# An audio block's rotary attention: the pair swap by copies of channel halves in place of swapped projections

**Profiler page.** One profiled execution on the slowest core, in us unless ns is written; L12 is line 12 of the kernel. 1 busy time (PEld: TensorE's weight loads), 2 busy tenths in 40 slices (PEclk: granted clock), 3 DMA queues, 4 the chain that ended last, 5 costly groups with the idle time before them and its releaser, 6 DMA issues.

```text
span 730.4 us, 19168 instructions
## 1 busy us (share of the span) xinstructions
PE 637.5 (87%) x6890; PEld 549.0 (75%) x6890; DVE 579.2 (79%) x1133; ACT 470.2 (64%) x927; POOL 430.6 (59%) x333
## 2 busy tenths in 40 slices
PE   4777969989799779873999999799999999999982
PEld 3455656766576468762999999698999999999982
DVE  0869859989887868980788888588999989999973
ACT  1234435664335367772888888587888888888870
POOL 0111112111166766787888688068888888888883
PEclk9899989999899989995999999899999999999996
DMA  7704626463423124112444444244444433222121
GB/s 284 264 0 137 199 85 221 138 219 122 136 78 100 39 60 129 50 38 66 108 129 126 122 130 114 77 119 120 131 127 127 106 103 81 52 61 65 49 67 49
DMA packets 108144, 80.87 MB, mean 111 GB/s; under 512 B 20178, under 2 KB 103442, under 8 KB 107797
## 3 DMA queue, kind: packets, MB, share of 16 engines
q1 hardware_dynamic: 86565, 62.14, 27.7%
q0 software_dynamic: 20480, 16.68, 9.4%
q10 hardware_dynamic: 1008, 0.82, 0.4%
HBM read 41.98 MB, written 37.36 MB: 109 GB/s over the span
## 4 chain that ended last, share of the span: by engine, by line
POOL 40%; PE 25%; issue 15%; DVE 13%; DMA 3%; ACT 3%; POOLq 0%; DVEq 0%; SPq 0%; ACTq 0%
POOL x_slots L450 21%; POOL w L459 17%; DVE flow L1005 2%; PE y_ps L518 2%; PE pre_ps L587 2%; PE y_ps L664 2%; PE y_ps L665 2%; PE y_ps L666 2%; PE pre_ps L650 2%; PE pre_ps L651 2%; PE pre_ps L652 2%; DVE st L973 1%; PE xp_ps L578 1%; DMA w<-y_slots,pos 1%; DVE mx L944 1%
## 5 line engine op out<-in xcount | busy, mean ns | idle before, releaser
L838 ACT ACTIVATE flow<-pre_ps,b,down 128x256 f32<-128x256 f32 (+1 forms) x576 | 277.2, 561 | 36.0 <-DVE flow L1195 12.5
L459 POOL DMA_INDIRECT w<-y_slots,pos x128 | 203.7, 1592 | 59.7 <-issue 38.4
L664 PE MATMUL y_ps<-whi,flow 128*128 (+1 forms) x1152 | 208.5, 224 | 9.5 <-DVE flow L1195 9.4
L450 POOL DMA_INDIRECT x_slots<-w,pos x128 | 185.0, 1445 | 53.6 <-issue 46.7
L665 PE MATMUL y_ps<-wlo,flow 128*128 (+1 forms) x1152 | 206.8, 222 | 0.0
L666 PE MATMUL y_ps<-whi,flow 128*128 (+1 forms) x1152 | 206.6, 222 | 0.0
L1195 DVE SCALAR_TENSOR_TENSOR flow<-flow,up 128x1024 f16<-128x1024 f32 (+1 forms) x144 | 182.3, 1266 | 0.4
L1188 DVE TENSOR_SCALAR flow<-flow,up 128x1024 f16<-128x1024 f32 (+1 forms) x144 | 115.5, 802 | 64.5 <-PE y_ps L666 34.9
L664 PEld LDWEIGHTS y_ps<-whi,flow 128*128 128x128 f16 (+1 forms) x1152 | 135.2, 117 | 16.3 <-DVE flow L1195 10.1
L665 PEld LDWEIGHTS y_ps<-wlo,flow 128*128 128x128 f16 (+1 forms) x1152 | 135.3, 117 | 0.9
L666 PEld LDWEIGHTS y_ps<-whi,flow 128*128 128x128 f16 (+1 forms) x1152 | 135.4, 118 | 0.0
(11 more groups left out here) (160 smaller groups left out, 1108.3 us busy)
## 6 DMA issues: line engine op xcount, KB each, us to landing
x_slots<-zeros SPq DMA_DIRECT2D x40, 256.0 KB, 5.5
xr_in<-x_slots SPq DMA_DIRECT2D x80, 128.0 KB
y_slots<-flow SPq DMA_DIRECT2D x80, 128.0 KB
flow<-in_x SPq DMA_DIRECT2D x12, 750.0 KB, 6.9
w<-in_rw SPq DMA_DIRECT2D x2, 2048.0 KB, 10.9
x_tok<-xsplit SPq DMA_DIRECT2D x16, 250.0 KB
out<-h_all SPq DMA_DIRECT2D x16, 250.0 KB
h_all<-in_x SPq DMA_DIRECT2D x4, 750.0 KB, 8.0
```

Of the source, the lines that this page charges most:

```text
L450: nc.gpsimd.indirect_dma_start(x_slots[h], bass.IndirectOffsetOnAxis(ap=pos[0:T, b, k:k + 1], axis=0), rows_all[0:T, b, :], None).then_inc ...
L459: nc.gpsimd.indirect_dma_start(gat[0:T, g % GBUF, b, k, :], None, y_slots[h], bass.IndirectOffsetOnAxis(ap=pos[0:T, g * GROUP + b, k:k + 1 ...
L664: nc.tensor.matmul(dsts[t], h, hi, start=first and f == 0, stop=False)
L838: last = nc.scalar.activation(gel[:, par, f * TILE:f * TILE + n], pre_ps[:, par, f // 2, (f % 2) * TILE:(f % 2) * TILE + n], ACT.Gelu, bia ...
```

**Old kernel.**

| what | value |
|---|---|
| median of three runs | 731.8 us (731.58 to 739.81) |
| the profiled execution's own time; its span | 732.28 us; 730.4 us |
| mean granted TensorE clock, share of full speed | 0.949 |
| busy: PE, DVE, ACT, POOL | 637.5, 579.2, 470.2, 430.6 us |
| L1005, VectorE rotary product, 64 of them | 728 ns each |
| projections L556 and L557 in step 1, starts on TensorE | 41.83 and 42.67 us |
| L792, ScalarE copy of 125x512 out of PSUM | 597 ns |
| L428 and L432, the two reductions over partitions: GpSimd idle ahead of them | 8.5 and 5.8 us ("issue") |

**Computes.**

```python
h = tok(x, weight, bias)                       # (64, 125, 128)
z = layernorm(h)
k, q, v = z @ Wk + bk, z @ Wq + bq, z @ Wv + bv
def rotate(z):                                 # channel pairs (z0, z1)
    return stack([cos * z0 - sin * z1, sin * z0 + cos * z1])
wei = softplus(where(mask, rotate(k) @ rotate(q).T * C ** -0.5, -inf))
h = h + (wei @ v) @ Wp + bp
t = layernorm(h)
shared = sum over 2 of gelu(t @ sw1 + sb1) @ sw2 + sb2
top_v, top_i = top_k(softmax(t @ gate_w.T + gate_b), 2)
routed = sum over the 2 chosen experts of top_v * (gelu(t @ rw1 + rb1) @ rw2 + rb2)
out = h + shared + routed
```

**Patch.** The host orders the channels of Wq and Wk with the even ones first. The swapped value of a channel is then in the other half of the partitions, so the two swapped projections are dropped: ScalarE copies each half of q and k out of PSUM into the other half's partitions, GpSimd multiplies these by the sines, and VectorE multiplies by cosines and adds. v gets a PSUM bank of its own, and weights times values runs one step later. The split of the bias rows and the high part of the expert weights move to GpSimd; the maxima are joined by a store to DRAM and a load spread over all partitions, and reduced by VectorE. The orders of the stages change, scatters start at step 12 with four a step (in place of step 11 and five), and twelve shared pairs go ahead of the routed ones in place of ten.

```diff
 SJ = B // 2
-SJA = 10
+SJA = 12          # shared expert pairs run ahead of the routed ones
-WGROUPS = 5
-WFIRST = 4
+WGROUPS = 7
+WFIRST = 2
...
-        q_ps, qs_ps = pre_ps[:, 0, 0, :], pre_ps[:, 0, 1, :]
-        k_ps, ks_ps = pre_ps[:, 1, 0, :], pre_ps[:, 1, 1, :]
-        v_ps, pv_ps = q_ps, ks_ps
+        q_ps, v_ps = pre_ps[:, 0, 0, :], pre_ps[:, 0, 1, :]
+        k_ps, pv_ps = pre_ps[:, 1, 0, :], pre_ps[:, 1, 1, :]
...
+# GpSimd
+            def split_biases(i):
+                rest, part, kept = (biasw[:, 4 * n:4 * n + 4, :] for n in range(3))
+                part16 = bias[:]
+                eng.wait_ge(s_folded, 1)
+                link_b(nc.gpsimd.tensor_tensor(rowb[:, 3, :], rowb[:, 3, :], rowb[:, 4, :], ALU.add))
+                link_b(nc.gpsimd.tensor_copy(rest, rowb[:, 0:4, :]))
+                for k in range(BPARTS):
+                    link_b(nc.gpsimd.tensor_copy(part16, rest))
+                    link_b(nc.gpsimd.tensor_copy(part, part16))
+                    link_b(nc.gpsimd.tensor_tensor(rest, rest, part, ALU.subtract))
+                    link_b(nc.gpsimd.tensor_scalar(part, part, ident[0:BPARTS, k:k + 1], None, ALU.mult))
...
+                nc.gpsimd.tensor_copy(bias[:], kept).then_inc(s_bias, 1)
+
+            def spread(n, c):
+                nc.gpsimd.dma_start(maxima[n], mx[:, c]).then_inc(s_mxout[n], 16)
+                eng.wait_ge(s_mxout[n], 16)
+                nc.gpsimd.dma_start(mxrows[n], maxima[n].rearrange("(o p) n -> o p n", o=1).to_broadcast([P, P, c.stop - c.start])
+                                    ).then_inc(s_mxall[n], 16)
...
-            def join_gate(i):
-                eng.wait_ge(s_mx, 1)
-                nc.gpsimd.partition_all_reduce(mxall[:, 3:4], mx[:, 3:4], P, ABSMAX).then_inc(s_mxall, 1)
...
+            def sine(n, g, part):
+                done(eng, s_shift, 2 * g + n + 1)
+                v = rparts[:, part].rearrange("p (b t) -> p b t", t=T)
+                nc.gpsimd.tensor_tensor(v, v, rope[:, part:part + 1, :].to_broadcast([P, GROUP, T]), ALU.mult).then_inc(s_sin, 1)
...
-            first_step = PART_GROUPS[0] + 3
-            per_step = 5
+            first_step = PART_GROUPS[0] + 4
+            per_step = 4
...
-            pipeline([(rstd2, -1), (scatter_four, 0, at(first_step, NG)), (join_gate, 0, at(0)), (join_maxima, 0, at(3)), (rstd1, 2),
-                      (scatter_one, 0, at(first_step, NG))])
-            for n in range((NG + 1 - first_step) * per_step, PART_B[0] * TOP):
+            pipeline([(rstd1, 1), (sine_q, 0), (sine_k, 0), (split_biases, 0, at(-1)), (spread_gate, 0, at(-1)), (scatter_two, 0, at(first_step, NG - 1)),
+                      (rstd2, -1), (w_high, 0, at(WFIRST, WFIRST + WGROUPS - 1)), (spread_maxima, 0, at(1)),
+                      (scatter_more, 0, at(first_step, NG - 1))])
+            for n in range((NG - first_step) * per_step, PART_B[0] * TOP):
                 scatter(n)
...
 # TensorE
             def qk(g):
+                done(eng, s_lnt, g + 1)
+                done(eng, s_cos, 2 * g)
+                nc.tensor.matmul(q_ps[:, 0:GT], wmat[:, 0, :], ln_t, start=True, stop=True).then_inc(s_qk, 1)
+                done(eng, s_shift, 2 * g)
+                nc.tensor.matmul(k_ps[:, 0:GT], wmat[:, 1, :], ln_t, start=True, stop=True).then_inc(s_qk, 1)
...
-                nc.tensor.matmul(q_ps[:, 0:GT], wmat[:, 0, :], ln_t, start=True, stop=True).then_inc(s_qk, 1)
-                done(eng, s_lg, g - 2)
-                nc.tensor.matmul(qs_ps[:, 0:GT], wmat[:, 1, :], ln_t, start=True, stop=True).then_inc(s_qk, 1)
-                nc.tensor.matmul(k_ps[:, 0:GT], wmat[:, 2, :], ln_t, start=True, stop=True).then_inc(s_qk, 1)
-                done(eng, s_h2, g)
-                nc.tensor.matmul(ks_ps[:, 0:GT], wmat[:, 3, :], ln_t, start=True, stop=True).then_inc(s_qk, 1)
...
-            pipeline([(qk, 0), (ranks_early, 0, at(RANK_STEP)), (v_mm, 0), (h_first, 2), (s_mm, 0), (h_rest, 2), (fold_once, 0, at(-2)), (t2, -1), (lg, -2), (t1, 1), (pv, 0)],
-                     last=NG - 1)
+            pipeline([(qk, 0), (ranks_early, 0, at(RANK_STEP)), (pv, -1), (v_mm, 0), (t2, -2), (h_first, 2), (s_mm, 0), (t1, 1), (lg, -2), (h_rest, 2),
+                      (fold_once, 0, at(-2))], last=NG - 1)
...
+# ScalarE
+            def shift(n, g, src, part):
+                done(eng, s_rope, 2 * g - 1 + n if g else 0)
+                for lo, hi in ((0, P // 2), (P // 2, P)):
+                    src_lo = P // 2 - lo
+                    last = nc.scalar.activation(rparts[lo:hi, part], src[src_lo:src_lo + P // 2, 0:GT], ACT.Identity,
+                                                bias=colb[src_lo:src_lo + P // 2, n:n + 1])
+                last.then_inc(s_shift, 1)
...
-            pipeline([(v_out, 0), (ln_out, 1), (softplus_abs, 0), (softplus_log, 0),
-                      (h_out, 2), (ln_t_out, 1), (x_t_out, -1), (logits_out, -2), (w_high, 0, at(WFIRST, WFIRST + WGROUPS - 1))], last=NG - 1)
+            pipeline([(shift_q, 0), (shift_k, 0), (v_out, 0), (ln_out, 1), (x_t_out, -2), (softplus_abs, 0), (softplus_log, 0),
+                      (ln_t_out, 1), (h_out, 2), (logits_out, -2)], last=NG - 1)
...
 # VectorE
-            def rope_part(g, n):
-                done(eng, s_qk, 4 * g + n + 1)
-                src = (q_ps, qs_ps, k_ps, ks_ps)[n]
+            def cosine(g, n, src, part):
+                done(eng, s_rope, 2 * g)
                 nc.vector.scalar_tensor_tensor(
...
+            def cosine_q(g):
+                done(eng, s_shift, 2 * g + 1)
+                cosine(g, 0, q_ps, 0)
...
-            pipeline([(max_gate, 0, at(-1)), (fold_out, 0, at(-1)), (h2_out, -1), (stats2, -1), (rope_q, 0), (moments2, -1), (shift1, 1), (split_biases, 0, at(-1)), (rope_qs, 0), (rope_k, 0),
-                      (gate_scale, 0, at(1)), (scales, 0, at(4)),
-                      (routing_early, 0, at(first, first + 2)), (x_out, -1),
-                      (max_w1, 0, at(0, 1)), (w_low, 0, at(WFIRST + 1, WFIRST + WGROUPS)), (weights, 0), (stats1, 2), (moments1, 2),
-                      (max_w2, 0, at(1, 2)), (routing_late, 0, at(first, first + 2))])
+            pipeline([(max_gate, 0, at(-1)), (fold_out, 0, at(-1)), (stats1, 1), (moments1, 1), (cosine_k, 0), (cosine_q, 0), (shift1, 1), (max_w1, 0, at(-1)), (rope_q, 0), (h2_out, -1), (rope_k, 0), (max_w2, 0, at(0)),
+                      (gate_scale, 0, at(1)), (routing_early, 0, at(first, first + 2)), (scales, 0, at(2)), (stats2, -1), (moments2, -1),
+                      (w_low, 0, at(WFIRST + 1, WFIRST + WGROUPS)), (x_norm, -1), (weights, 0), (x_split, -1), (max_rest, 0, at(0)), (routing_late, 0, at(first, first + 2))])
...
 # host: channels split into even ones, then odd ones
-    swap = np.arange(D).reshape(-1, 2)[:, ::-1].reshape(-1)
+    apart = np.arange(D).reshape(-1, 2).T.reshape(-1)
...
-        "wmat": np.stack([wq, wq[:, swap], wk, wk[:, swap], arr("L0_attn_Wv").T, arr("L0_attn_Wp")], axis=1),
+        "wmat": np.stack([wq[:, apart], wk[:, apart], arr("L0_attn_Wv").T, arr("L0_attn_Wp")], axis=1),
```

More of the change, by code:

```diff
@@ L60, in build @@
     x_tok = nc.dram_tensor("x_tok", [B * T, 2 * D], F16).ap()
+    maxima = [nc.dram_tensor(f"maxima{n}", [P, w], F32).ap() for n, w in enumerate((1, 3))]
     x_slots = [nc.dram_tensor(f"x_slots{h}", [PART_TILES[h] * TILE, 2 * D], F16).ap() for h in range(2)]
@@ L85, in lg_bank @@
         def lg_bank(g):
-            return (qs_ps if g < NG - 2 else t1_ps)[0:T, 0:GROUP * E]
+            return (pv_ps if g < NG - 2 else t1_ps)[0:T, 0:GROUP * E]
         def shared_bank(n):
@@ L95, in rank_banks @@
             n = PART_B[h] * E
-            bank = t2_ps if h == 0 else t1_ps
-            return bank[0:T, 0:n], bank[0:T, n:2 * n]
+            return t1_ps[0:T, 0:n], t1_ps[0:T, n:2 * n]
         wt = sb("wt", [P, CTX, D], F32)
-        wmat = sb("wmat", [P, 6, D], F32)
+        wmat = sb("wmat", [P, 4, D], F32)
         rope = sb("rope", [P, 4, T], F32)
-        colb = sb("colb", [P, 5], F32)
+        colb = sb("colb", [P, 3], F32)
         wvp = sb("wvp", [P, D], F32)
@@ L169, in build @@
         xt_all = sb("xt_all", [P, 2, B * T], F16)
+        x_alt = [xt_all[:, h, B * T - CTX * GT:].bitcast(F32).rearrange("p (c n) -> p c n", c=CTX) for h in range(2)]
         logits_and_second = sb("logits_and_second", [P, B * (E + 1)], F32)
@@ L212, in build @@
         s_zero = [sem(f"part{h}_zeroed") for h in range(2)]
-        s_mx = sem("maxima_taken")
-        s_mxall = sem("maxima_joined")
+        s_mxg, s_mx = sem("gate_maxima_taken"), sem("maxima_taken")
+        s_folded = sem("bias_rows_known")
+        s_mxout, s_mxall = [sem(f"maxima{n}_stored") for n in range(2)], [sem(f"maxima{n}_spread") for n in range(2)]
         s_scale = sem("scales_chain")
@@ L275, in build, with x_columns @@
         N_FIRST, N_SETUP, N_ATT, N_ATT2 = 2, 6, 3, 4
-        ALT = (1, 3, 5, 7)
         RANK_STEP = PART_GROUPS[0] + 3
-        def x_buffer(g):
```

(146 more changed lines are left out.)

79 lines of the change are left out of this document (38 added, 41 removed).

**After the run.** Slower: a run takes 3.3% more time than it did.

| kernel | median | runs | ratio to before, 95% interval |
|---|---|---|---|
| before | 732.14 us | 731.58 to 739.81 | |
| after | 758.26 us | 756.09 to 759.97 | 1.033 (1.0257 to 1.0403), slower |

The account below looks back on a forecast made before the run. The prediction took one long GpSimd chain of scatters and gathers as the bound. Attention ending about 32 us earlier, less 27 us of deferred scatters, plus 2 or 3 us from the gathers, gave 731.8 - 8 = 724 us, range 703 to 745.

Parts of the forecast that it names:

- The end is the end of the scatters plus about 275 us: GpSimd chain: after its 128 scatters come expert tiles, a store and 128 gathers, so the end follows the scatters by about 275 us.
- Steps of 11.7 us: Attention steps: 11.7 us each from 13.1, since two projections and two rotary products go; 15 x 1.4 = 21 us.
- The bias split moves to GpSimd, 10 us later: Start of attention: the bias split, ready on VectorE at 27.0, goes ahead of GpSimd's first sines, an estimated 10 us later.
- Early steps return about 20 us: Early attention steps, slowed by the maxima and two reductions over partitions: they return about 20 us more.
- 14 scatters are pushed behind attention, 27 us: GpSimd's scatters: only 16 fit into attention where 30 did, so 14 x 1.9 = 27 us are pushed behind it.
- -3: End of the kernel: two fewer shared pairs there may give the gathers 2 or 3 us.
- The strongest way to the other side: Longer hand-over through ScalarE and GpSimd keeps steps near 13 us; 14 deferred scatters show, 747 us; any slower outcome got 0.17.

**Why the prediction of a small gain was wrong.**

The prediction was 724 us from 731.8, with a range of 703 to 745; the kernel took 758.26 us, 3.3% slower than before. The main cause is the work that the change gives to GpSimd, the engine whose scatters and gathers set the end. With the sines, the bias split and the high part of the weights taken off GpSimd again and its scatters scheduled as they had been, and the dropped projections left dropped, the kernel took 710.9 us, 3% faster than before.

1. **"The end is the end of the scatters plus about 275 us": held.** It was 268.9 us behind the scatters in the changed kernel and 266.9 to 269.5 us in six variants of it that put back one, three or all four of these moves. The scatters ended at 455.33 us before and at 485.36 us after, so the question was only what delayed them.

2. **"Steps of 11.7 us" in place of 13.1, 21 us in all: this is the step that failed first, and by most.** The sum took 1.5 to 1.7 us a step off VectorE and TensorE, added a step up along projection, ScalarE's copy, sines, scores and softplus to "nearly 11 us" without a row behind it, and put no price on GpSimd's products. From step 4 to step 15 the steps took 13.9 us before and 14.5 us after (steps 4 to 8: 13.3 and 14.6), so that 6.2 us were lost where 21 were to be gained.

   The path of a step had moved. From step 4 to step 8 before, 40.8 of the 53.2 us of the chain lay on TensorE; from step 4 to step 7 after, all 43.9 us lay on VectorE (20.7), GpSimd (11.2) and issue, time for which the profile shows no wait (11.5). With two projections gone and the stages in a new order, the path no longer ran over TensorE, and the next one, VectorE and GpSimd by turns, was longer. On it, VectorE's two products of 0.73 us were gone, but its shift of four elements rose from 0.137 us to 0.96 us in the mean, and its sum of q from 0.680 to 1.421 us: in most steps both end only after a product of GpSimd. That is 1.6 us, more than the products had cost. With the sines back on VectorE, which then does two operations more, the shift took 0.175 us and the sum 0.679 us, steps were 13.7 us apart, and the kernel took 744.6 us. Part of the 1.6 us is a plain wait: the sum of q needs GpSimd's first product, so that VectorE would have stood waiting for it after a quick shift. How much of the gain is the one and how much the other was not separated.

   The Trainium skill, SBUF — State Buffer, section "SBUF: two separate sides", states that VectorE and GpSimd share one pair of ports under an exclusive lock, held for a whole instruction, and that a VectorE operation with two SBUF inputs takes part in it when GpSimd reads SBUF. The trace agrees: in step 8 of the changed kernel the shift, begun under GpSimd's first product, ended with it (166.24 and 166.22 us), and where the sum of q started 0.25 us ahead of GpSimd's second product, the sum kept its 0.68 us and the product took 1.45 us in place of 1.16. An addition of VectorE with one input from PSUM ran wholly under that product in 0.69 us, where it takes 0.68 us in other steps.

3. **The high part of the expert weights was left out of the sum.** It went from ScalarE to GpSimd, two operations of 2.12 us in each of steps 2 to 8; on ScalarE the same piece takes 0.905 us. Under them VectorE's normalisation took 2.09 us in place of 1.11 us. With this alone put back the steps fell from 14.6 to 13.8 us and the kernel took 752.4 us.

4. **"The bias split moves to GpSimd, 10 us later": right in kind, too small.** The split runs there from 20.16 to 38.3 us, 11 us later than before, and then GpSimd waits 7.0 us for the store of the gate's maximum, ahead of the first sines. The sum for k of step 0 came 17.1 us late. With the split back on VectorE it came 7.6 us late, and the kernel took 747.0 us.

5. **"Early steps return about 20 us": 8 us.** The 20 had no row behind it. The lateness of the sum for k fell from 17.1 us at step 0 to 9.1 us at step 4, and by step 8 it was 14.2 us again. Where GpSimd was freed of all four, the same four steps returned 13.2 us.

6. **"14 scatters are pushed behind attention, 27 us": the size was too large, the direction right.** GpSimd's last normalisation factor of attention (one over the standard deviation of each token's row) came 17.0 us later (280.79 against 263.81 us), the scatters' end 30.0 us later, so the deferral cost 13 us. The prediction counted 30 scatters within attention before and 16 after; ahead of that last factor the traces have 25 and 16. So nine were pushed behind it, at 1.45 us each and not 1.9. Part of it was not needed: with scatters from step 11 on, when GpSimd had been idle, the stretch from that factor to the scatters' end was 189.2 us in place of 204.6, the factor came 8.4 us later, and the kernel took 749.6 us.

   The terms as measured: 17.1 us late at step 0, 8 us regained by step 4, 6.2 us lost again by step 15, 1.7 us more to the last factor, 13 us for the deferred scatters, together 30 us, less 6.2 us behind the scatters: 24 us on the span (730.4 to 754.3 us). The predicted terms were +10, -20, -21, +27 and -3.

7. **The strongest way to the other side had the right place and half the reason.** It gave 747 us by a longer hand-over through ScalarE and GpSimd that keeps the steps near 13 us. ScalarE's half copies (43.0 us in all) are also in the kernel of 710.9 us, whose steps were 12.6 us apart, and between steps 4 and 7 of the changed kernel the chain never lies on ScalarE. So ScalarE's part did not hold the steps at 14.6 us. GpSimd's part was real: with the bias split, the weights and the scatters put back and only the sines left on it, the kernel took 727.6 us, and taking the sines off as well brought 16.7 us more. From step 4 to step 8 of the kernel of 710.9 us the chain lies on VectorE (28.4 of 50.4 us), GpSimd's normalisation factors (9.9) and issue (11.6), and not on ScalarE or TensorE: this path, and not the hand-over, is 12.6 us long where the prediction had 11.7.

8. **Dropping the projections is not shown to be wrong in itself.** The 710.9 us of the kernel without the four moves show that the rest of the change together gains 3%: two dropped projections, half copies on ScalarE, a new order of stages, maxima joined by DMA and twelve leading shared pairs. Of the 23.0 us between its span and that of the kernel before, 8.2 lie behind the end of the scatters, where no projection stands. Which part of the rest gains how much was not tried.

**What to carry to other kernels.**

Find the engine that sets the end by the chain, and price first what a change gives to that engine; here it was GpSimd, at 59% busy time, and not the fuller TensorE and VectorE. Ask next which engines the chain of one step lies on, before the change and after it: an operation taken off an engine saves its time only until another path is the longest, and that path has to be priced as well. Work moved from VectorE to GpSimd was not taken off VectorE here, since GpSimd's operations slowed VectorE's (the shift, the sum of q and the normalisation) and VectorE had to wait for their results: count both in VectorE's rows, and look for operations that are long for their size (1.03 us for four elements). A busy time that does not fall after operations were removed is such a sign.

**What the runs showed of the hardware that was not expected.**

- GpSimd's multiplication by a column of scales is far slower than its copy: 1.56 us for 3x512 float32 (L445), 0.60 us for the copy of the same shape (L440), and 2.12 us for 128x736 into float16. VectorE took 0.47 us for the 3x512 one. The Trainium skill, GPSIMD Engine Reference, section "4.1 Engine selection", calls operations with one input roughly line rate; the copy may be, this operation is not.
- GpSimd's product of two float32 tensors of 500 columns took 1.17 us and VectorE's 0.67 us, 1.75 times as long. The Trainium skill, GPSIMD Engine Reference, section "4.1 Engine selection", gives about twice for operations with two inputs. The trace comes near it.
- The waits are in the duration and not in the idle time: of the 25.0 us that the shift and the sum of q lost over 16 steps (15.4 + 22.7 us against 2.2 + 10.9 us before), the list of waits shows nothing, since the rows count them as busy.
- It goes the other way as well: while VectorE computed the low part of the weights (126.17 to 128.02 us), two operations of GpSimd on four elements took 0.85 and 1.62 us, where their means before were 0.224 and 1.020 us; both are on the chain.
- GpSimd waited 7.0 us for its store of one number for each partition to land, issued at 38 us in the changed kernel, 2.1 us for the second store later (three numbers for each partition), and 12.1 us for the first when it was issued at 20.4 us with the bias split back on VectorE.
